# Experts in quads: a 128x128 product between two pairs, and two scatters in flight

**Profile.** One profiled execution on the slowest core, in us unless ns is written; L12 is line 12 of the kernel. 1 busy time (PEld: TensorE's weight loads), 2 busy tenths in 40 slices (PEclk: granted clock), 3 DMA queues, 4 the chain that ended last, 5 costly groups with the idle time before them and its releaser, 6 DMA issues. The chain is left out here.

```text
span 1994.4 us, 29705 instructions
## 1 busy us (share of the span) xinstructions
PE 1781.8 (89%) x8866; PEld 923.1 (46%) x8866; DVE 1316.0 (66%) x3710; ACT 838.7 (42%) x2962; POOL 710.4 (36%) x903
## 2 busy tenths in 40 slices
PE   3789999999999999999999999999999785787886
PEld 1345555554545455555554555555555443222221
DVE  1566777777777777777777878787877655534333
ACT  0354545454545454545454545454545511122221
POOL 1344434343434344343434343433333310222332
PEclk9889999999999999999999999999999897888888
DMA  4000101010101010101010101010004052699883
GB/s 170 22 1 11 43 13 43 12 42 12 42 12 42 12 42 12 42 12 42 12 42 12 42 12 42 12 42 12 32 12 185 2 195 109 227 325 342 300 258 55
DMA packets 36163, 144.40 MB, mean 72 GB/s; under 512 B 3024, under 2 KB 3280, under 8 KB 31824
## 3 DMA queue, kind: packets, MB, share of 16 engines
q1 hardware_dynamic: 28944, 125.96, 16.8%
q0 software_dynamic: 7168, 17.83, 4.1%
HBM read 117.29 MB, written 26.48 MB: 72 GB/s over the span
## 5 line engine op out<-in xcount | busy, mean ns | idle before, releaser
L398 POOL TENSOR_SCALAR ex<-ex,rden 128x128 f32<-128x128 f32 (+1 forms) x512 | 406.1, 809 | 530.2 <-DVE cmul L662 530.2
L454 ACT ACTIVATE ex<-psum,low 128x128 f32<-128x128 f32 (+1 forms) x1024 | 417.2, 421 | 417.4 <-DVE low L653 417.4
L887 PE MATMUL psum<-wqkv_sb,xnT 128*128 128x512 f32 x768 | 354.4, 605 | 0.8 <-issue 0.8
L653 DVE TENSOR_REDUCE low<-psum 128x2 f32<-128x256 f32 (+1 forms) x512 | 260.0, 549 | 92.1 <-PE psum L917 92.1
L887 PE MATMUL psum<-wo_sb,oT 128*128 128x512 f32 x512 | 226.0, 595 | 2.1
L887 PEld LDWEIGHTS psum<-wqkv_sb,xnT 128*128 128x128 f32 x768 | 139.9, 192 | 154.2 <-issue 154.2
L454 ACT ACTIVATION_READ_ACCUMULATOR ex<-psum,low 128x1 f32 x1024 | 209.6, 205 | 0.0
L671 DVE SCALAR_TENSOR_TENSOR diff<-ex,cmul 128x128 f32<-128x128 f32 (+1 forms) x512 | 189.5, 431 | 25.6 <-POOL ex L398 25.4
L377 POOL TENSOR_SCALAR ve<-mv 128x1 f32<-128x1 f32 x96 | 25.8, 269 | 430.5 <-DVE mv L618 430.5
L462 ACT COPY diffT<-psum 128x384 f32<-128x384 f32 x256 | 112.6, 495 | 116.2 <-PE psum L897 114.1
L887 PEld LDWEIGHTS psum<-wo_sb,oT 128*128 128x128 f32 x512 | 94.8, 190 | 111.3 <-issue 111.3
(11 more groups left out here) (159 smaller groups left out, 2549.6 us busy)
## 6 DMA issues: line engine op xcount, KB each, us to landing
w_slot<-wexp SPq DMA_DIRECT2D x32, 2304.0 KB, 10.1
table<-row SPq DMA_DIRECT2D x16, 576.0 KB, 2.8
xt<-x SPq DMA_DIRECT2D x16, 512.0 KB, 3.5
ct<-ctx SPq DMA_DIRECT2D x16, 512.0 KB, 3.5
x<-x SPq DMA_DIRECT2D x16, 512.0 KB, 3.4
out<-x SPq DMA_DIRECT2D x16, 512.0 KB, 2.7
wqkv_sb<-wqkv SPq DMA_DIRECT2D x3, 1024.0 KB, 9.5
wo_sb<-wo SPq DMA_DIRECT2D x1, 2048.0 KB, 15.2
```

The lines of the kernel that those rows point to most:

```text
L398: ins = nc.gpsimd.tensor_scalar(ex[:, j % 2, 2 * h, s], ex[:, j % 2, 2 * h, s], rden[:, j % 2, k:k + 1], None, ALU.mult)
L454: ins = nc.scalar.activation(ex[:, j % 2, q, s], psum[:, q, s], ACT.Exp, bias=low[:, j % 2, k:k + 1], scale=-1.0, accum_out=den[:, j % 2, ...
L653: ins = vec.tensor_reduce(low[:, j % 2, at:at + 2], psum[:, 2 * h:2 * h + 2, t * P:P + 2 * t * P], AX.X, ALU.min)
L887: return nc.tensor.matmul(out_, lhsT, rhs, start=start, stop=stop)
```

**Old kernel.**

| | before |
|---|---|
| median of 3 runs (lowest to highest) | 2006.82 us (1995.06 to 2008.66) |
| the profiled execution, its span | 1996.16 us, 1994.4 us |
| TensorE clock granted, mean | 0.948 |
| busy: PE, DVE, ACT, POOL | 89%, 66%, 42%, 36% |
| HBM traffic over the span | 144.40 MB, 72 GB/s |
| expert stage: first gather issued, last scatter issued | at 1698.96 and 1983.92 us |
| 24 weight loads, from issue to landing | 10.0 us median, 8.7 to 11.9 |
| gathers, from issue to landing, 1740 to 1900 us | 8.6 us median, 4.5 to 12.2 |
| scatters, from issue to landing, whole stage | 6.9 us median, 4.7 to 12.4 |
| POOL waits for the scatter before, in the expert stage | 138.5 us in 24 waits |
| hidden layers of the last pairs begin at | 1952.47, 1959.17, 1965.87 us |
| the added product of one pair (line 1359) | 2 passes of 614 ns |

**Task.**

```python
def _moe(x, router_w, w1, v1, w2):      # E, K, F, C = 64, 8, 192, 64
    wts, idx = jax.lax.top_k(jax.nn.softmax(x @ router_w.T, axis=-1), K)
    wts = wts / jnp.sum(wts, axis=-1, keepdims=True)
    ...                                 # pos: place of a token in its expert, valid = pos < C
    xg = jnp.zeros((E, C, D), x.dtype).at[e_s, pos_c].add(jnp.where(valid[:, None], x[tok_s], 0.0))
    h = silu(einsum('ecd,efd->ecf', xg, w1)) * einsum('ecd,efd->ecf', xg, v1)
    y = einsum('ecf,efd->ecd', h, w2)
    yr = y[e_s, pos_c] * jnp.where(valid, w_s, 0.0)[:, None]
    return jnp.zeros((T, D), x.dtype).at[tok_s].add(yr)
```

**Patch.** Pairs are taken two by two, as quads. The tokens that the second pair of a quad shares with the first are found by one more comparison, over all 128 partitions; after the second pair's result is complete it is multiplied by that 128x128 matrix (`cross`) and added to the first pair's sum in PSUM, and the second pair's doubled tokens go to spare rows. The two scatters of a quad then touch different rows, and GpSimd issues them one behind the other, waiting once per quad for both scatters of the quad before. The results take three PSUM banks in place of two, the turned gate one in place of two. The first pair's result is copied out after the product, as one 128x512 copy; the waits for a free result buffer count whole quads. The spare rows behind the output grow from 128 to 256. The diff, cut to its core:

```diff
-    tokrow = sb("tokrow", [P, PAIRS, CAP])
-    same = sb("same", [P, PAIRS, CAP])
+    cross = sb("cross", [P, QUADS, 2, CAP])
+    same = [sb(f"same{n}", [P, QUADS, CAP]) for n in range(2)]
+    shifted = [sb(f"shifted{n}", [P, QUADS]) for n in range(3)]
+    seen = sb("seen", [P, QUADS])
...
-    gate_ps = [psum[:, 4 + n, 0:2 * P] for n in range(2)]
-    y_ps = [psum[:, 6 + n, :] for n in range(2)]
+    gate_ps = psum[:, 4, 0:2 * P]
+    y_ps = [psum[:, 5 + n, :] for n in range(3)]
...
-            sp.dma_start(toks, rows_to[0:PAIRS, 0, :]).then_inc(toks_out, 16)
-            sp.wait_ge(toks_out, 16)
-            everyone = toks.rearrange("k c -> (k c)").unsqueeze(0).broadcast_to([P - CAP, PAIRS * CAP])
-            sp.dma_start(tokrow[CAP:P, :, :].rearrange("p k c -> p (k c)"), everyone).then_inc(toks_in, 16)
+            for h in range(2):
+                for pp, to in enumerate((toks[0].rearrange("(q h c) -> h q c", h=2, c=CAP), toks[1].rearrange("(h q c) -> h q c", h=2, c=CAP))):
+                    src = rows_to[h * PAIRS:(h + 1) * PAIRS, 0, :]
+                    sp.dma_start(to[h], src[pp::2, :]).then_inc(toks_out, 16)
+            sp.wait_ge(toks_out, 64)
+            sp.dma_start(cross[:, :, :, :].rearrange("p q h c -> p (q h c)"), toks[0].unsqueeze(0).broadcast_to([P, PAIRS * CAP])).then_inc(toks_in, 16)
+            sp.dma_start(same[1][CAP:P, :, :].rearrange("p q c -> p (q c)"),
+                         toks[1, 0:QUADS * CAP].unsqueeze(0).broadcast_to([P - CAP, QUADS * CAP])).then_inc(toks_in, 16)
...
-            def add(k):
-                pool.wait_ge(y_in, k + 1)
-                if k:
-                    pool.wait_ge(added, 16 * k)
+            def add(k, done):
+                pool.wait_ge(done, k // 2 + 1)
                 nc.gpsimd.indirect_dma_start(
                     out=out, out_offset=bass.IndirectOffsetOnAxis(ap=to_idx[:, k:k + 1], axis=0),
                     in_=y[k % RINGS][:, :], in_offset=None, compute_op=ALU.add).then_inc(added, 16)
@@ -1193,11 +1202,15 @@
             pool.wait_ge(from_in, 1)
             for k in range(RINGS):
                 fetch(k)
-            pool.wait_ge(to_in, 1)
-            for k in range(PAIRS):
-                if k + RINGS < PAIRS:
-                    fetch(k + RINGS)
-                add(k)
+            pool.wait_ge(to_in, 2)
+            for q in range(QUADS):
+                for k in (2 * q, 2 * q + 1):
+                    if k + RINGS < PAIRS:
+                        fetch(k + RINGS)
+                if q:
+                    pool.wait_ge(added, 32 * q)
+                add(2 * q + 1, last_in)
+                add(2 * q, first_in)
             pool.wait_ge(added, PAIRS * 16)
...
             def second_half(k):
                 if k >= RINGS:
-                    act.wait_ge(added, 16 * (k - RINGS + 1))
+                    act.wait_ge(added, 32 * ((k - RINGS) // 2 + 1))
                 act.wait_ge(y_full, k + 1)
-                nc.scalar.copy(y[k % RINGS][CAP:P, :], y_ps[k % 2][CAP:P, :]).then_inc(y_second, 1)
+                nc.scalar.copy(y[k % RINGS][CAP:P, :], y_ps[k % 3][CAP:P, :]).then_inc(y_second, 1)
...
             vec.tensor_copy(from_idx[0:CAP, :], turn_ps[0][0:CAP, 0:PAIRS])
             vec.tensor_copy(from_idx[CAP:P, :], turn_ps[0][CAP:P, PAIRS:EXPERTS]).then_inc(from_in, 1)
             dve.wait_ge(to_turned, 1)
-            vec.tensor_copy(to_idx[0:CAP, :], turn_ps[1][0:CAP, 0:PAIRS])
+            vec.tensor_copy(to_f[0:CAP, :], turn_ps[1][0:CAP, 0:PAIRS])
             vec.tensor_copy(to_f[CAP:P, :], turn_ps[1][CAP:P, PAIRS:EXPERTS]).then_inc(same_in, 1)
 
             late = slice(CAP, P)
+            target = [to_f[:, :].rearrange("p (q n) -> p n q", n=2)[:, n, :] for n in range(2)]
+            index = [to_idx[:, :].rearrange("p (q n) -> p n q", n=2)[:, n, :] for n in range(2)]
             dve.wait_ge(same_in, 1)
-            dve.wait_ge(toks_in, 16)
-            vec.tensor_tensor(same[late, :, :], tokrow[late, :, :], to_f[late, :].unsqueeze(2).broadcast_to([P - CAP, PAIRS, CAP]),
-                              ALU.is_equal).then_inc(same_in, 1)
-            vec.tensor_scalar(moved[late, :], to_f[late, :], -1.0, tab[late, SPCOL:SPCOL + 1], ALU.mult, ALU.add).then_inc(same_in, 1)
-            dve.wait_ge(same_in, 3)
-            vec.tensor_reduce(dup[late, :], same[late, :, :], AX.X, ALU.max).then_inc(same_in, 1)
-            dve.wait_ge(same_in, 4)
-            vec.tensor_tensor(moved[late, :], moved[late, :], dup[late, :], ALU.mult).then_inc(same_in, 1)
-            dve.wait_ge(same_in, 5)
-            vec.tensor_tensor(to_idx[late, :], to_f[late, :], moved[late, :], ALU.add).then_inc(to_in, 1)
+            dve.wait_ge(toks_in, 32)
+
+            def equal(dst, tokens, rows, n):
+                held_by = target[n][rows, :].unsqueeze(2).broadcast_to(list(tokens.shape))
+                return vec.tensor_tensor(dst, tokens, held_by, ALU.is_equal)
+
+            step = [0]
+
+            def then_dup(ins):
+                step[0] += 1
+                ins.then_inc(inner_in, 1)
+                dve.wait_ge(inner_in, step[0])
+
+            def moved_where(flags, rows, n, dst, away):
+                then_dup(vec.tensor_scalar(away[rows, :], target[n][rows, :], -1.0, tab[rows, SPCOL + n:SPCOL + n + 1], ALU.mult, ALU.add))
+                then_dup(vec.tensor_tensor(away[rows, :], away[rows, :], flags, ALU.mult))
+                return vec.tensor_tensor(dst, target[n][rows, :], away[rows, :], ALU.add)
+
+            vec.tensor_copy(index[0][0:CAP, :], target[0][0:CAP, :])
+            equal(same[0][late, :, :], cross[late, :, 0, :], late, 0).then_inc(cross_in, 1)
+            equal(same[1][late, :, :], same[1][late, :, :], late, 1).then_inc(cross_in, 1)
+            dve.wait_ge(cross_in, 2)
+            then_dup(vec.tensor_reduce(dup[late, 0:QUADS], same[0][late, :, :], AX.X, ALU.max))
+            then_dup(vec.tensor_reduce(dup[late, QUADS:PAIRS], same[1][late, :, :], AX.X, ALU.max))
+            moved_where(dup[late, 0:QUADS], late, 0, index[0][late, :], shifted[0]).then_inc(to_in, 1)
+            then_dup(moved_where(dup[late, QUADS:PAIRS], late, 1, target[1][late, :], shifted[1]))
+            everyone = cross[:, :, :, :].rearrange("p q h c -> p q (h c)")
+            equal(everyone, everyone, slice(0, P), 1).then_inc(cross_in, 1)
+            dve.wait_ge(cross_in, 3)
+            then_dup(vec.tensor_reduce(seen[:, :], everyone, AX.X, ALU.max))
+            moved_where(seen[:, :], slice(0, P), 1, index[1][:, :], shifted[2]).then_inc(to_in, 1)
 
...
-            def first_half(k):
+            def last_pair(k):
+
                 dve.wait_ge(merged, k + 1)
-                vec.tensor_copy(y[k % RINGS][0:CAP, :], y_ps[k % 2][0:CAP, :]).then_inc(y_in, 1)
+                vec.tensor_copy(y[k % RINGS][0:CAP, :], y_ps[k % 3][0:CAP, :]).then_inc(last_in, 1)
+
+            def first_pair(q):
+
+                k = 2 * q
+                dve.wait_ge(crossed, q + 1)
+                vec.tensor_copy(y[k % RINGS][:, :], y_ps[k % 3]).then_inc(first_in, 1)
 
             silu(0)
             for k in range(PAIRS):
+                if k >= 3 and k % 2:
+                    first_pair((k - 3) // 2)
                 if k + 1 < PAIRS:
                     silu(k + 1)
-                if k:
-                    first_half(k - 1)
-            first_half(PAIRS - 1)
+                if k and (k - 1) % 2:
+                    last_pair(k - 1)
+            last_pair(PAIRS - 1)
+            first_pair(QUADS - 1)
...
             def output_layer(k):
                 w2a = w_slot[k % SLOTS][:, W13:W13 + W2A].rearrange("p (h d) -> p h d", h=2)
                 w2b = w_slot[k % SLOTS][:, W13 + W2A:WPAIR]
                 pe.wait_ge(gT_in, k + 1)
-                if k >= 2:
-                    pe.wait_ge(y_in, k - 1)
+                if k >= 3:
+                    pe.wait_ge((first_in, last_in)[(k - 3) % 2], (k - 3) // 2 + 1)
                 for h, s in enumerate(halves):
-                    mm(y_ps[k % 2][s, :], gT[k % 2][:, 0, s], w2a[:, h, :], start=True, stop=False, skip_group_check=True)
+                    mm(y_ps[k % 3][s, :], gT[k % 2][:, 0, s], w2a[:, h, :], start=True, stop=False, skip_group_check=True)
                 for h, s in enumerate(halves):
-                    ins = mm(y_ps[k % 2][s, :], gT[k % 2][s, 1, s], w2b[s, :], start=False, stop=(h == 1), skip_group_check=True)
+                    ins = mm(y_ps[k % 3][s, :], gT[k % 2][s, 1, s], w2b[s, :], start=False, stop=(h == 1), skip_group_check=True)
                 ins.then_inc(y_full, 1)
 
             def merge(k):
                 pe.wait_ge(y_second, k + 1)
-                if k == 0:
-                    pe.wait_ge(same_in, 2)
-                mm(y_ps[k % 2][0:CAP, :], same[CAP:P, k, :], y[k % RINGS][CAP:P, :], start=False, stop=True,
+                if k < 2:
+                    pe.wait_ge(cross_in, k + 1)
```

(42 more changed lines are left out.)

**Effect.** New time over old: 1.0094, so slower.

The changed kernel takes 2023.39 us, the median of 9 runs (2015.48 to 2025.29), beside 2003.02 us for the kernel before in as many runs (1992.69 to 2009.62). The ratio is 1.0094, with a 95% interval of 1.0075 to 1.0112, so about 19 us slower (15 to 22).

A forecast was written before the change was run, and what follows sets the result against it. It took full DMA engines to bound the loop at 8.7 us a pair, from 9.0. Its terms, +6 -11 +5 -4 = -4 us, led from 2006.8 to about 2003 us, range 1980 to 2029.

The forecast's parts named there:

- within 1%: Whole kernel: the outcome class of a time within 1% of the kernel before, given chance 0.45.
- four terms: Whole kernel: +6 us before the first silu, -11 in the loop, +5 in the last pairs, -4 at the end.
- The preparation, +6 us: Ahead of the first silu: index lists +5.5 us, stores and broadcast about 2, under 2 of slack; +6 us.
- 8.7 us a pair at best: Expert loop: weight load 6.35 us plus gather and scatter 2.3 fill the DMA engines, so 9.0 falls to 8.7 at best.
- About 11 us gained in the loop: Expert loop: about 6 us over 18 pairs, and perhaps 5 more at 1900 to 1922 us, where late gathers held TensorE.
- That two scatters in flight gain nothing on full engines: Expert loop: flights are long because DMA engines are full, so two scatters in flight would not halve the 9.0 us.
- The product between pairs, +5 us in the last pairs: Last four or five quads, where TensorE sets the pace: two passes of about 0.6 us a quad cost some 5 us.
- The end, -4 us: Very end: two scatters fly together instead of in turn, a product and a copy precede one; about -4 us.
- The strongest way to slower: Expert loop: scatters land late, the four result buffers stall second-half copies 2 us a quad, 12 quads; 2035 us with the start.
- The sum, 24 + 6 us on 2006.8: Slower case: 2 us a quad over 12 quads plus 6 us of the start, which the prediction gave as 2035 us.

**Why the prediction was wrong.**

Forecast was 2003 us, four less than before; it came out at 2023.39 us, 19 us slower by the ratio of 1.0094. The range of 1980 to 2029 held the time and "within 1%" was the likeliest class, but the sign was wrong and the two largest of its four terms missed by far. That the time fell into the range owes something to luck.

**The main cause.** The kernel is slower because the lists of doubled tokens are built ahead of the first silu, where TensorE (12.4 us), ScalarE and GpSimd stand still for them, and because the loop earned nothing against it. The old loop with the new preparation alone took 2017.81 us beside 2003.38, a ratio of 1.0067 or +13.4 us (9 to 17) of the +19. The other 5 us (about 0 to 11) are the rest of the change, which should have gained 10: with the scatters in pairs, the gathers stayed behind them.

**The preparation, +6 us: half of what it was.** The first silu came 12.1 us later, counted from the first instruction of the stage. VectorE's own work was forecast as 5.5 us and is 6.3 (11.5 for 5.2). The four stores through HBM and the wider loads back were forecast as 2 us and are 7.6, which is the larger miss: the wait for the lists is 12.86 us in place of 5.25, stores that land after 3.0 us followed by loads that land after 8.5 us. The 1.78 us of slack that VectorE had comes off: 6.3 + 7.6 - 1.8 = 12.1.

**"8.7 us a pair at best": wrong size.** The argument was that the DMA engines were full, so that the loop could go from 9.0 us a pair to 8.7 and no further. I divided the weight queue's share by the 17 loads issued in the stretch; by the bytes moved (41.80 MB at 2.36 MB each) it was 17.7 loads, 6.1 us each, which makes 8.4 us a pair rather than 8.7. The changed kernel with its gathers issued a quad earlier does 8.0 us a pair with the engines full; the kernel before did 8.8 from its first to its last weight load, and the changed one 9.1. There was room for nearly 20 us in the loop.

**"About 11 us gained in the loop": the step that failed.** I priced the scatters' waits and the bytes, and didn't ask when the gathers leave, for which TensorE waits. GpSimd, working in order, issues them behind both scatters of the quad before, on the same queue. They flew 12.7 us in place of 8.6, and TensorE waited 43.1 us for them, as it had waited 39.6 before. So GpSimd's waits for scatters fell by 106 us and the loop did not get shorter: from the first to the last weight load it took 209.7 us, and the old loop behind the same preparation took 210.6. With the preparation at +12, five products at +5 and the end at -1, the loop's part of the +19 comes out near +3 (an estimate), where -11 was forecast. Issued a quad earlier, so that they leave 1.3 us after their buffer has come free and not 17.9, the gathers gave back 33 us by the ratios (2023.39 to 1989.69 us), at nearly the same flight (11.7 us). Issued between the two scatters, they gave back 18 us (2006.91 us), with a flight of 7.7 us. The Trainium skill, page "DMA: Bandwidth & Descriptors", section "Two DMAs through the same engine are not ordered", says that within one queue of one DMA engine descriptors start in order; the flights in the changed kernel agree, 6.1 to 9.6 us with one scatter in flight in front and 12.3 to 15.2 us with two.

**That two scatters in flight gain nothing on full engines: wrong.** The changed kernel with its two scatters made to fly in turn took 2043.38 us, 18 us more. There one lands after 7.9 us; of two that fly together each lands after 10.7 us.

**The product between pairs, +5 us in the last pairs: right by the trace.** It takes 1.06 us, and the pairs after the last weight load hold five of them. No run had the product alone.

**The end, -4 us: was -0.8.** Four us were to be gained because the two last scatters fly together. They did, but those of the quad before had left 6 us earlier, so they still waited for them: from the last hidden layer to the end it is 27.7 us, 28.5 before.

**The strongest way to slower: another mechanism.** I feared late scatters holding ScalarE's copies, at 2 us a quad over 12 quads; it waited 3.3 us for them, less than the 14.0 before. The sum, 24 + 6 us on 2006.8, is 2037 and not 2035, and either lies above the range that was given. That stall comes only once the gathers are early (46.0 us), in a kernel that is faster all the same.

What stays open: why issuing each gather one pair earlier makes the kernel before 14 us faster (1991.91 us beside 2003.38), which its trace doesn't show; and what besides the number of scatters in front sets a gather's flight, since it was 9.7 us in one kernel with one scatter in front and 7.7 in another.

**What to carry to other kernels.**

When an in-order engine issues both loads that the next stage waits for and stores that nobody waits for, issue each load as soon as its buffer is free, ahead of the stores, and look again at its place whenever the stores are bunched. Judge it by how long before its use it leaves, not by its flight alone. Count preparation that runs once at its full length if every engine waits for it, and price a store and reload through HBM by its flights, not by its bytes. To get a bound from the DMA engines' busy share, divide it by the bytes moved and not by the loads issued in the stretch; and the share says nothing of the one transfer that a stage waits for.

**What the runs showed of the hardware.**

A wait of TensorE can cost more than its length. Here is the changed kernel around the gather that landed at 1800.2 us (windows view; the last three numbers are granted clock, share of the DMA engines, GB/s):

```profile
1786.00:1790.00 4.00, 4.00 (x19) 1.22 (x20) 2.78 (x7) 1.26 (x4) 2.00 (x2) 1.00 0.99 330
...
1800.00:1806.00 6.00, 5.74 (x14) 1.60 (x14) 0.00 (x0) 1.17 (x2) 0.00 (x0) 0.60 0.23 41
1806.00:1812.00 6.00, 6.00 (x31) 2.26 (x32) 3.47 (x9) 1.29 (x3) 3.58 (x3) 1.00 1.00 353
```

TensorE was at 1.00 of its clock, 2.4 GHz, had nothing to do for 6.5 us, and started again with 0.60 granted in the mean of the next 6 us, which, between the two levels of 1.2 and 2.4 GHz, means most of them at 1.2. The transposes and the output layer after the wait took 1.12 + 1.90 + 1.77 us, and 0.59 + 1.01 + 1.00 us one pair later: 2.2 us on top of the wait. The Trainium skill, page "TensorE: Matmul & The Clock Gate", part 1, names these two levels and says that idleness brings the lower one; the trace agrees.

From 1800 to 1806 us the DMA engines had little to do either, 0.23 of their time and 41 GB/s, because the next weight load is issued when the output layer is done. A late gather of some 0.3 MB thus idles the engines that it waited on.
